# Splitting the second layer's first operands in the block before it, with layer norm statistics in four parts

## The diff under test

A class `Lead` holds the cut key weights, the cut context columns of groups 0 and 1 and the key bias, in SBUF that stays through both blocks. In the experts' block SyncE loads the context columns and the bias behind the key weights, and GpSimd, after the weights of the last expert, makes the four `hi` and `lo` tiles (128x1024 each). The projections read them with no wait; their own loads of these columns and of the key bias, and ScalarE's and VectorE's cuts of them, are gone. ScalarE rounds the query weights after the odd units of group 0 instead of before them. VectorE's layer norm statistics are worked out four batches at a time, before the even units of groups 0 to 3, instead of all 16 at the start.

```diff
@@ -762,6 +762,34 @@
 FF = 512
 KF = FF // P
 UNITS = NG * KF
+
+
+H1, DK = 16, 64
+HD = H1 * DK
+NC = HD // P
+HQ = 4
+NQ = H1 // HQ
+
+
+class Lead:
+
+
+    def __init__(self, nc, ctx):
+        def high(n, shape):
+            return ctx.enter_context(nc.sbuf_tensor(f"lead_{n}", shape, F32R, side="right"))
+
+        self.wk_hi, self.wk_lo = high("wk_hi", [P, HD]), high("wk_lo", [P, HD])
+        self.hi, self.lo = high("hi", [P, 2, GT]), high("lo", [P, 2, GT])
+        self.bk = ctx.enter_context(nc.sbuf_tensor("lead_bk", [P, NC], F32, side="right"))
+        self.cut_done = nc.alloc_semaphore("lead_cut_done")
+        self.cuts = 0
+
+    def cut_in(self, g, raw, zeros, hi, lo):
+        g.tensor_tensor(hi, raw, zeros, ALU.add).then_inc(self.cut_done, 1)
+        self.cuts += 1
+        g.wait_ge(self.cut_done, self.cuts)
+        g.tensor_tensor(lo, raw, hi.bitcast(F32), ALU.subtract).then_inc(self.cut_done, 1)
+        self.cuts += 1
 
 
 def experts_layer0(nc, io, keep):
@@ -801,6 +829,7 @@
         downed, parted, acced = sem("b_downed"), sem("b_parted"), sem("b_acced")
         turned, x_done = sem("b_turned"), sem("b_x_done")
         empty, empty_zero, empty_done = sb("b_empty", [P, ROW]), sem("b_empty_zero"), sem("b_empty_done")
+        lead, lead_ctx = keep["lead"], sb("b_lead_ctx", [P, 2, GT])
         emptied = sem("b_emptied")
 
         def experts(eng, body):
@@ -845,6 +874,9 @@
 
                 sp.wait_ge(w2_lo_done, 1)
                 sp.dma_start(w_first[:], io["wK"].rearrange("c (i f) -> c i f", i=2)).then_inc(keep["wk_in"], 16)
+                sp.dma_start(lead_ctx[:], io["ctxT"][:, 0:2 * GT].rearrange("c (k t) -> c k t", k=2)
+                             ).then_inc(keep["lead_in"], 16)
+                sp.dma_start(lead.bk[:], io["bK"]).then_inc(keep["lead_in"], 16)
 
                 def refill(e, b):
 
@@ -886,6 +918,12 @@
                                   w2_hi_done, w2_lo_done, e + 1)
 
                 experts(g, body)
+                g.wait_ge(keep["wk_in"], 16)
+                g.wait_ge(keep["lead_in"], 32)
+                twice = zeros[:].unsqueeze(1).broadcast_to([P, 2, FF])
+                pair = lambda a: a[:].rearrange("p (i f) -> p i f", i=2)
+                lead.cut_in(g, w_first[:], twice, pair(lead.wk_hi), pair(lead.wk_lo))
+                lead.cut_in(g, lead_ctx[:], twice, lead.hi[:], lead.lo[:])
 
             @block.tensor
             def _(t):
@@ -1076,11 +1114,6 @@
                 add_to_x(3)
 
 
-H1, DK = 16, 64
-HD = H1 * DK
-NC = HD // P
-HQ = 4
-NQ = H1 // HQ
 
 
 def head(q, j):
@@ -1134,19 +1167,17 @@
         ctx_in = [sem(f"c_ctx_in{k}") for k in range(NG)]
         ln = LayerNorm(nc, ctx, "c_ln")
         ln.place_xn(nc, ctx)
-        wk, wk_in = keep["w_first"][:].rearrange("p i f -> p (i f)"), keep["wk_in"]
-        wv = wk
-        wk_hi, wk_lo = sb("c_wk_hi", [P, HD], F32R), sb("c_wk_lo", [P, HD], F32R)
+        wv = keep["w_first"][:].rearrange("p i f -> p (i f)")
+        lead = keep["lead"]
+        wk_hi, wk_lo, hi, lo = lead.wk_hi, lead.wk_lo, lead.hi, lead.lo
         wq_hi, wq_lo = sb("c_wq_hi", [P, HD], F32R), sb("c_wq_lo", [P, HD], F32R)
-        bq, bk, bv, bq8 = sb("c_bq", [P, NC]), sb("c_bk", [P, NC]), sb("c_bv", [P, NC]), sb("c_bq8", [P, NC])
+        bq, bk, bv, bq8 = sb("c_bq", [P, NC]), lead.bk, sb("c_bv", [P, NC]), sb("c_bq8", [P, NC])
         bo_rows, bias_rows = sb("c_bo_rows", [P, D]), sb("c_bias_rows", [P, D])
 
-        hi, lo = sb("c_hi", [P, 2, GT], F32R), sb("c_lo", [P, 2, GT], F32R)
         tr_ps = ctx.enter_context(nc.psum_tensor("c_tr", [P, 2, GT], F32))
         out_ps = ctx.enter_context(nc.psum_tensor("c_out", [P, 4, GT], F32))
         bias_ps = ctx.enter_context(nc.psum_tensor("c_bias", [P, GT], F32))
         w_in, wv_in = sem("c_w_in"), sem("c_wv_in")
-        wk_hi_done, wk_lo_done = sem("c_wk_hi_done"), sem("c_wk_lo_done")
         wq_hi_done, wq_lo_done = sem("c_wq_hi_done"), sem("c_wq_lo_done")
         wv_hi_done, wv_lo_done = sem("c_wv_hi_done"), sem("c_wv_lo_done")
         bq8_done = sem("c_bq8_done")
@@ -1172,15 +1203,12 @@
                     cols = slice(k * GT, k * GT + GT)
                     sp.dma_start(ctxT[:, cols], io["ctxT"][:, cols]).then_inc(ctx_in[k], 16)
 
-                load_ctx(0)
-                load_ctx(1)
-                for dst, src in ((wq, "wQ"), (bq[:], "bQ"), (bk[:], "bK"), (bv[:], "bV")):
+                for dst, src in ((wq, "wQ"), (bq[:], "bQ"), (bv[:], "bV")):
                     sp.dma_start(dst, io[src]).then_inc(w_in, 16)
                 sp.dma_start(wo[:], io["wO"].rearrange("(m p) o -> p m o", p=P)).then_inc(w_in, 16)
                 sp.dma_start(bo_rows[:], io["bO"].broadcast_to([P, D])).then_inc(w_in, 16)
                 load_ctx(2)
                 load_ctx(3)
-                sp.wait_ge(wk_lo_done, 1)
                 sp.dma_start(wv, io["wV"]).then_inc(wv_in, 16)
 
                 for n in range(2):
@@ -1207,11 +1235,10 @@
             def _(t):
                 def group(i):
                     w_hi, w_lo = (wk_hi, wk_lo) if i < NG else (wq_hi, wq_lo)
-                    if i == 0:
-                        t.wait_ge(wk_lo_done, 1)
                     if i == NG:
                         t.wait_ge(wq_lo_done, 1)
-                    t.wait_ge(lo_done, i + 1)
+                    if i >= 2:
+                        t.wait_ge(lo_done, i - 1)
                     for u, m in units(i):
                         if u >= 4:
 
@@ -1223,7 +1250,7 @@
                 def turn(k):
 
                     if k >= 2:
-                        t.wait_ge(lo_done, NG + k - 1)
+                        t.wait_ge(lo_done, NG + k - 3)
                     for m in range(GB):
                         n = GB * k + m
                         t.wait_ge(ln.xn_done, n + 1)
@@ -1233,7 +1260,7 @@
                 group(0)
                 group(1)
 
-                t.wait_ge(w_in, 16 * 6)
+                t.wait_ge(w_in, 16 * 5)
                 for m in range(NC):
                     ins = t.matmul(bias_ps[:, 0:D], bv[:, m:m + 1].broadcast_to([P, P]), wo[:, m, :],
                                    start=(m == 0), stop=(m == NC - 1))
@@ -1248,12 +1275,8 @@
 
             @block.scalar
             def _(a):
-                a.wait_ge(wk_in, 16)
-                a.activation(wk_hi[:], wk, ACT.Copy).then_inc(wk_hi_done, 1)
-
                 def round_group(i):
-                    if i >= 2:
-                        a.wait_ge(unit_mm, (i - 1) * NC)
+                    a.wait_ge(unit_mm, (i - 1) * NC)
                     if i < NG:
                         a.wait_ge(ctx_in[i], 16)
                         src = ctxT[:, i * GT:i * GT + GT]
@@ -1272,14 +1295,13 @@
                             a.activation(target(i, m), unit_ps(u), ACT.Identity, bias=bq8[:, m:m + 1],
                                          scale=float(DK) ** -0.5).then_inc(odd_out, 1)
 
-                round_group(0)
-                round_group(1)
-                a.wait_ge(w_in, 16 * 6)
-                a.activation(wq_hi[:], wq, ACT.Copy).then_inc(wq_hi_done, 1)
-                a.activation(bq8[:], bq[:], ACT.Copy, scale=float(DK) ** -0.5).then_inc(bq8_done, 1)
-                a.wait_ge(bq8_done, 1)
                 for i in range(2 * NG):
                     odd_units(i)
+                    if i == 0:
+                        a.wait_ge(w_in, 16 * 5)
+                        a.activation(wq_hi[:], wq, ACT.Copy).then_inc(wq_hi_done, 1)
+                        a.activation(bq8[:], bq[:], ACT.Copy, scale=float(DK) ** -0.5).then_inc(bq8_done, 1)
+                        a.wait_ge(bq8_done, 1)
                     if i == 1:
                         a.wait_ge(wv_in, 16)
                         a.activation(wv_hi[:], wv, ACT.Copy).then_inc(wv_hi_done, 1)
@@ -1290,7 +1312,7 @@
             def _(v):
                 def rest_group(i):
                     src = ctxT[:, i * GT:i * GT + GT] if i < NG else tr_ps[:, i % 2, :]
-                    v.wait_ge(hi_done, i + 1)
+                    v.wait_ge(hi_done, i - 1)
                     v.tensor_tensor(lo[:, i % 2, :], src, hi[:, i % 2, :].bitcast(F32),
                                     ALU.subtract).then_inc(lo_done, 1)
 
@@ -1304,17 +1326,14 @@
                             v.tensor_scalar(target(i, m), unit_ps(u), bq[:, m:m + 1], float(DK) ** -0.5,
                                             ALU.add, ALU.mult).then_inc(even_out, 1)
 
-                v.wait_ge(wk_hi_done, 1)
-                v.tensor_tensor(wk_lo[:], wk, wk_hi[:].bitcast(F32), ALU.subtract).then_inc(wk_lo_done, 1)
-                rest_group(0)
-                ln.statistics(v, x)
-                rest_group(1)
-                v.wait_ge(w_in, 16 * 6)
                 for i in range(2 * NG):
+                    if i < NG:
+                        ln.statistics(v, x, GB * i, GB * i + GB)
                     even_units(i)
                     if i < NG:
```

(4 more changed lines are left out.)

## The program it belongs to

```python
x = x + _L0_xattn_ref(_layernorm(x), ctx_1024, ctx_1024, ...)
x = x + _L0_ffn_ref(_layernorm(x), ...)        # 8 experts: gelu(x @ W1 + b1) @ W2 + b2, weighed by the gate
x = x + _L1_xattn_ref(_layernorm(x), ctx_1024, ctx_1024, mask, ...)
x = x + _L1_ffn_ref(_layernorm(x), ...)

def _L1_xattn_ref(Q, K, V, attnMask, wQ_w, wQ_b, wK_w, wK_b, ...):
    q = (Q @ wQ_w.T + wQ_b)...                 # 2048 x 128 @ 128 x 1024, Q is the normalised x
    k = (K @ wK_w.T + wK_b)...                 # 2048 x 128 @ 128 x 1024, K is the context
    ...
```

## The kernel as it stood

| | before |
|---|---|
| median of 3 runs | 805.93 us (804.66 to 807.33) |
| profiled execution, its own time | 807.56 us |
| its span in the profile | 805.8 us |
| PE busy | 655.0 us (81%) |
| DVE busy | 556.2 us (69%) |
| ACT busy | 505.4 us (63%) |
| POOL busy | 328.2 us (41%) |
| mean granted TensorE clock | 0.903 |

### One profiled run, no edit

How to read it: one execution, slowest core, us unless ns; L and a number is a source line. 1 busy time by engine, 2 the same in 40 slices (tenths; PEclk the granted TensorE clock), 3 DMA queues, 4 the chain that set the end, 5 groups by cost and what they waited for, 6 DMA issues and landing times. The chain is left out here.

```text
span 805.8 us, 16102 instructions
## 1 busy us (share of the span) xinstructions
PE 655.0 (81%) x5159; PEld 499.9 (62%) x5159; DVE 556.2 (69%) x1129; ACT 505.4 (63%) x1146; POOL 328.2 (41%) x308
## 2 busy tenths in 40 slices
PE   4367665658999999996899788978888597899990
PEld 2245444437878878885677577857777464566660
DVE  7689898996587888777874777877979434233332
ACT  3677777736788878884454688877777542344440
POOL 4546555584023332200430454466484413433232
PEclk9757788856999999999899899999999989899995
DMA  4695443411499996200300021121220010211105
GB/s 124 147 225 134 77 104 75 90 15 53 117 164 182 169 185 119 62 22 26 117 0 1 9 85 49 49 63 57 58 62 13 23 35 30 57 42 40 39 22 156
DMA packets 121735, 62.43 MB, mean 77 GB/s; under 512 B 66099, under 2 KB 110006, under 8 KB 121537
## 3 DMA queue, kind: packets, MB, share of 16 engines
q1 hardware_dynamic: 98112, 46.37, 24.4%
q10 hardware_dynamic: 21280, 10.95, 9.3%
q0 software_dynamic: 2272, 4.24, 1.6%
HBM read 41.11 MB, written 19.83 MB: 76 GB/s over the span
## 5 line engine op out<-in xcount | busy, mean ns | idle before, releaser
L1020 DVE TENSOR_TENSOR b_in_lo<-b_inner,b_in_hi 128x512 fp32r<-128x512 f32 x128 | 99.2, 809 | 40.4 <-ACT b_in_hi L956 40.3
L968 ACT ACTIVATE b_inner<-b_up,b_b_now 128x512 f32<-128x512 f32 x128 | 87.5, 687 | 32.0 <-PE b_up L721 30.6
L1826 ACT ACTIVATE f_expd<-f_s,f_negmax 128x128 f32<-128x128 f32 x256 | 90.9, 379 | 11.7 <-DVE f_negmax L1886 11.6
L600 POOL TENSOR_TENSOR a_prob<-a_expd,a_rtotal 128x1024 f32<-128x1024 f32 x32 | 75.7, 2364 | 54.3 <-DVE a_rtotal L514 53.0
L1683 POOL TENSOR_TENSOR f_prob<-f_expd,f_rtotal 128x512 f32<-128x512 f32 x64 | 66.7, 1041 | 75.8 <-DVE f_rtotal L1894 73.2
L956 ACT ACTIVATE b_in_hi<-b_inner 128x512 fp32r<-128x512 f32 x128 | 79.8, 632 | 0.0
L2182 DVE TENSOR_TENSOR d_inner<-d_relu,d_u 128x512 f32<-128x512 f32 x39 | 26.8, 687 | 71.0 <-PE d_u L2076 68.6
L2048 POOL DMA_INDIRECT expert_rows<-d_y,d_rows x39 | 38.0, 974 | 84.2 <-DVE d_y L2189 82.7
L511 DVE TENSOR_REDUCE a_total<-a_expd 128x64 f32<-128x1024 f32 x32 | 62.8, 1964 | 9.5 <-ACT a_expd L553 9.5
L712 POOL TENSOR_TENSOR b_w_hi<-b_w,b_zeros 128x512 fp32r<-128x512 f32 x14 | 21.6, 1540 | 108.8 <-PE b_down L721 57.0
L1734 PE MATMUL f_t<-ident,f_prob 128*128 128x128 f32 x256 | 42.4, 290 | 23.5 <-POOL f_prob L1683 22.7
(11 more groups left out here) (276 smaller groups left out, 1715.4 us busy)
## 6 DMA issues: line engine op xcount, KB each, us to landing
routed_rows<-b_empty ACTq DMA_DIRECT2D x1, 8385.0 KB, 88.3
b_gate_rows<-gate_rows SPq DMA_DIRECT2D x8, 1024.0 KB, 14.6
kn<-k_parts SPq DMA_DIRECT2D x16, 288.0 KB
qn<-q_parts SPq DMA_DIRECT2D x16, 288.0 KB
b_w<-in_W_dram SPq DMA_DIRECT2D x14, 256.0 KB, 15.9
d_rows<-routed_rows SPq DMA_DIRECT2D x39, 65.0 KB, 1.8
qk<-in_Wg_dram SPq DMA_DIRECT2D x8, 256.0 KB, 2.8
qk<-in_Wu_dram SPq DMA_DIRECT2D x8, 256.0 KB, 3.1
```

The source lines that it names most:

```text
L600: g.tensor_tensor(prob[:, b, :, half * HT:half * HT + HT], expd[:, b, half, :, :], rtotal[:, half, :].unsqueeze(1).broadcast_to([P, H, HT] ...
L968: a.activation(inner[:, k % 2, c, :], up_ps[:, c, :], ACT.Gelu, bias=b1_now[:, b, c:c + 1]).then_inc(innered, 1)
L1020: v.tensor_tensor(in_lo[:, k % 2, c, :], inner[:, k % 2, c, :], in_hi[:, k % 2, c, :].bitcast(F32), ALU.subtract).then_inc(in_lo_done, 1)
L1826: ins = a.activation(expd[:, q, j, :], s_ps[:, q, j, :], ACT.Exp, bias=negmax[:, q, j:j + 1], accum_out=total[:, q, j:j + 1])
```

## Forecast, written ahead of the run

From groups 2 and 3, TensorE was taken as the limit up to the attention. Gap -4.0, statistics +1.0, GpSimd's work +0.3 and clock -1.0 gave -3.7 us, so 802.2 us, range 799.0 to 805.5.

## Timing with the edit

New time over old: 1.0067, so slower.

The changed kernel takes 812.50 us (median of 16 runs, 808.87 to 816.31) beside 807.37 us (16 runs, 803.50 to 811.16) of the kernel before on the same chips: a ratio of 1.0067, 95% interval 1.0045 to 1.0088. It is slower. The profiled executions span 810.2 and 805.8 us.

The account below looks back on a forecast made before the run.

Parts of the forecast that it names:

- 0.3 us for GpSimd's new work: Experts' block: GpSimd gets about 10 us more work; TensorE has slack of one step, so the loss is 0.3 us.
- The gap before the first projection: Start of projections: with operands ready, TensorE starts at about 379.9 instead of 383.94, taking 4.0 us from the path.
- Statistics in four parts: Groups 2 and 3: a quarter of the statistics ahead of a needed emptying costs about 0.5 us each, 1.0 us given back.
- a stall of 2 to 3 us: Group 1: VectorE's late rest of group 2 stalls TensorE 2 to 3 us, about the old order's loss; nothing gained.
- The clock at the start of the projections: Gap before the first projection: perhaps short enough to keep the clock, worth up to 2.5 us; 1.0 us counted.
- The strongest way to the other side: Experts' block stalls TensorE some 2 us; split statistics and group 2's late rest cost 3 us more: 807 us.
- a slower kernel: Whole kernel: chance of slower 0.05, beside faster 0.70 and within 0.3% 0.25.

## Review

### Why the prediction was wrong

**The main cause.** The kernel became 0.67% slower (1.0045 to 1.0088) because GpSimd's four cuts of 128x1024 in the experts' block held up VectorE's operations with two inputs in SBUF, and TensorE, which was busy all the time there, had to wait for VectorE. Added alone to the kernel before, the load and the cuts lengthened the stretch from the last expert's cuts to the last addition to x from 44.73 to 51.66 us, the same as in the changed kernel (51.58 us), and made the whole 1.08% slower (0.71% to 1.45%). With memsets in the place of the cuts, GpSimd as busy as with them, the stretch stayed at 44.73 us and the time at 1.0001 of before.

**The step that failed: 0.3 us for GpSimd's new work, measured 6.85 us.** The prediction took from a single row, a rest of 1.40 us beside a cut of 128x512, that TensorE's slack would cover the cuts. Three things in that term were wrong. First, 1.40 us was the price beside a cut of half the size: beside cuts of 2.7 to 2.9 us a rest took 2.5 us, one rest for each cut. The Trainium skill, "SBUF — State Buffer", section "SBUF: two separate sides", states that VectorE and GpSimd share a port pair as an exclusive lock which one instruction holds from start to end, and that a VectorE operation with two SBUF inputs contends for it only against a GpSimd operation that reads SBUF. The runs agree on each point: four rests took 10.13 us beside cuts and 2.6 us beside memsets, the multiply-add with data from PSUM kept its 0.74 us beside the cuts, and with the cuts in pieces of 256 a rest took 1.2 to 1.3 us. Second, the slack was not counted over the stretch: the old cuts fell where VectorE had just been idle for 1.96 us, the new ones follow at once, where VectorE has about 4.1 us of work in each step of 5.6 us and so 1.5 us to give; they took 1.9 us more for each of four rests and 1.4 us more for an addition. Third, the price of a wait was not only the wait: TensorE waited 3.6 us, and its granted clock fell from 1.00 to 0.50 (2.4 to 1.2 GHz), after it had been busy for 0.96 of 2.70 us; from 346.0 to 357.0 us the clock was at 0.54, 0.50 and 0.87 in three stretches in which TensorE was busy for 1.65, 2.23 and 5.40 us, so by estimate the low clock cost 1.65 x 0.46 + 2.23 x 0.50 + 5.40 x 0.13 = 2.6 us beside the waits. That makes 6.2 of the 6.85 us; some 0.4 us more are the first matmuls behind the three waits, which took 0.50, 0.80 and 0.80 us where the next ones took 0.39, 0.63 and 0.63 us. No run took the waits and the clock apart.

The size and the place of the cuts are what count, not their sum. As sixteen operations of 128x256 with no pause the stretch was 46.85 us, and as eight of 128x512, about one for each step, 45.90 us, and that kernel took 0.9972 of before (0.9948 to 0.9996).

**The gap before the first projection: 4.0 us predicted, 4.10 us measured.** It went from 6.19 to 2.09 us. This step was right.

**Statistics in four parts: 1.0 us given back, and nothing in groups 0 and 1; 1.72 us measured in all.** Groups 0 and 1 took 16.28 us (16.2 us before), with a wait of 2.19 us in group 1 where a stall of 2 to 3 us was predicted. From the bias product to the last emptying it was 39.25 us and 37.63 us before, 1.62 us more. The prediction gave 1.0 us for a quarter of the statistics ahead of an emptying in groups 2 and 3. That part was about right: TensorE's gaps there are 0.28 and 0.64 us longer than its usual pace. But the larger loss, 1.55 us, is in the first query group, where no statistics are left, and the prediction had nothing for it. In the changed kernel:

```profile
415.50 1.03 POOL L95 TENSOR_TENSOR c_ln_rstd<-c_ln_var_eps,c_ln_minus_half 128x4 f32<-128x4 f32 x1
416.50 2.40 POOL L1221 TENSOR_TENSOR c_wq_lo<-payload,c_wq_hi 128x1024 fp32r<-128x1024 f32 x1
418.87 2.39 POOL L1223 TENSOR_TENSOR wv_lo<-w_first,wv_hi 128x1024 fp32r<-128x1024 f32 x1
...
418.83 3.29 DVE L82 TENSOR_SCALAR c_ln_xn<-x,c_ln_mv,c_ln_rstd 128x128 f32<-128x128 f32 x4
...
423.43 0.50 PE L719 MATMUL c_out<-lead_hi,c_wq_hi 128*128 128x512 f32 x1 [1.38 <-DVE qk L1326]
```

GpSimd works through its own list in order, and its part of the statistics (`c_ln_rstd`) stands ahead of its rests of the query and value weights. With the statistics in four parts the last part comes at 415.50 us, so these rests run from 416.50 us on (from 392.65 us and from 402.04 us before). There they hold VectorE's last normalisation, 3.29 us instead of 1.11 us, and the emptying behind it comes late. In return a wait of 0.86 us in group 2 is gone, where the rest of the value weights had held VectorE before (1.02 us of gap): 0.28 + 0.64 + 1.55 - 1.02 = 1.45 of the 1.62 us. The wait in the first query group (1.36 and 1.39 us) is also in the two kernels with the smaller cuts; with the statistics whole again it and the long normalisation were both gone. It was not a plain loss, though: the later groups were then back at 37.59 us and groups 0 and 1 took 17.65 us, so that the whole stretch was only 0.29 us shorter. The limit in group 1 was ScalarE's order: with the context columns of group 2 rounded ahead of the query weights as well, the stretch fell from 55.24 to 51.83 us. The prediction had named that order as the cause of a stall, rightly, but not that the rest which follows would meet a GpSimd operation again (0.69 us became 2.22 us with the statistics whole).

**The clock at the start of the projections: 1.0 us counted as gain, none came.** The granted clock averaged 0.50 in the first 5.6 us of the projections in the changed kernel and 0.52 before, though TensorE's gap was shorter by 4.1 us. In both the clock fell after TensorE had little left to do at the end of the experts' block: it was busy for 1.59 of 4.00 us from 383 us on in the changed kernel and for 1.45 of 4.00 us from 375 us on before. The prediction took its 1.0 us from a gain of at most 2.5 us, which no row of its traces shows.

**The sum.** Predicted -4.0 + 1.0 + 0.3 - 1.0 = -3.7 us; by the traces -4.10 + 1.72 + 6.85 = +4.47 us (the clock's term lies in the second). The strongest way to the other side, as the prediction named it, a TensorE held up in the experts' block and costly statistics, is what happened, with 6.85 us in the place of the 2 us that it put on the first and 1.72 us in the place of the 3 us on the second. The prediction had given a slower kernel a chance of 0.05.

### What to carry to other kernels

Before work is moved to an idle GpSimd, ask not how long it is idle but what VectorE does beside it: operations with two inputs in SBUF wait for the whole GpSimd operation, so look at the longest single operation and at VectorE's idle time in each step of the engine that sets the pace. If it must go there, cut it small or tie one piece to each step: the same bytes cost 6.85 us as four operations, 2.1 us as sixteen and 1.2 us as eight spread over the steps. Look also at what GpSimd has to wait for ahead of the old work in its list: splitting the statistics put two of its operations into a place where they held VectorE. Where TensorE is always busy, a wait can also bring its clock down: 3.6 us of waits became 6.85 us here.

### What the hardware showed that I had not expected

- GpSimd's memset of 128x1024 (0.95 us each, twelve in a row) left VectorE's rests untouched, 2.59 us for four, while its operations that read SBUF held them: four rests took 10.13 us beside the cuts.
- The hold is felt by an operation with a single SBUF tensor input as well: the normalisation (128x128, four of them) took 3.29 us beside GpSimd's 128x1024 rests of the weights and 1.11 us without, in the changed kernel. VectorE's emptying of PSUM kept its 0.75 us.
- After a gap of 2.13 us and a sparse stretch ahead of it, the clock was already at 0.50 when the projections began in the changed kernel, and in the run with the cuts in pieces, with the same gap, it was still at 1.00 for the first three matmuls, of 0.39 to 0.47 us. What decides between the two was not looked into.
